# A gated quantized product in front of a feed-forward product: the first sixteen products by halves

**Profiler page.** The page is one execution under the profiler, slowest core; times in us unless marked ns, Lnnn a source line. Parts: engine busy times, 40 slices in busy tenths (PEclk is TensorE's granted clock), DMA queues, the critical chain, the costliest instruction groups (busy, mean ns, idle before and its releaser), DMA issues.

```text
span 691.4 us, 8828 instructions
## 1 busy us (share of the span) xinstructions
PE 668.9 (97%) x3210; PEld 309.7 (45%) x3210; DVE 429.3 (62%) x700; ACT 251.5 (36%) x279; POOL 109.7 (16%) x214
## 2 busy tenths in 40 slices
PE   3779999999999999999999999999999999999997
PEld 3534444444444444444444444444444444444443
DVE  4886257597345755566233449968988898665122
ACT  5664445016352443442202247619562221111000
POOL 1361000010000111001000100002032545213121
PEclk9989999999999999999999999999999999999999
DMA  8999937016392976856931547000365794745203
GB/s 306 401 318 260 319 105 268 1 32 137 85 289 45 237 150 156 235 132 149 205 117 44 153 152 241 5 0 2 62 121 103 114 237 87 203 81 130 83 1 121
DMA packets 144406, 101.71 MB, mean 147 GB/s; under 512 B 121584, under 2 KB 121584, under 8 KB 140400
## 3 DMA queue, kind: packets, MB, share of 16 engines
q1 hardware_dynamic: 144224, 101.21, 54.6%
q10 hardware_dynamic: 144, 0.00, 0.0%
HBM read 54.53 MB, written 16.78 MB: 103 GB/s over the span
## 4 chain that ended last, share of the span: by engine, by line
PE 93%; DMA 4%; SPq 1%; ACT 0%; DVE 0%; issue 0%; ACTq 0%; DVEq 0%
PE Y L847 32%; PE Y L820 31%; PE corr L904 14%; PE Y L904 14%; DMA KW<-in_ctx 2%; DMA stage<-in_ctx 2%; PE corr L836 2%; SPq L336 1%; ACT XT L656 0%; ACT XT L617 0%; DVE A1T L1175 0%; PE corr L865 0%; SPq L326 0%; DVE X L1373 0%; PE corr L932 0%
## 5 line engine op out<-in xcount | busy, mean ns | idle before, releaser
L820 PE MATMUL Y<-A,A1T 128*128 128x512 bf16 x1024 | 225.6, 382 | 1.5 <-DVE A1T L1175 1.5
L847 PE MATMUL Y<-KW,XT 128*128 128x512 fp8e4 x1024 | 221.7, 379 | 0.0
L820 PEld LDWEIGHTS Y<-A,A1T 128*128 128x128 bf16 x1024 | 100.8, 99 | 124.2 <-issue 5.7
L847 PEld LDWEIGHTS Y<-KW,XT 128*128 128x128 f16 x1024 | 99.0, 98 | 119.0
L989 DVE BATCH_NORM_STATS2 bn<-X 128x6 f32<-128x512 f32 (+1 forms) x128 | 78.9, 679 | 1.7 <-issue 1.6
L1124 DVE SCALAR_TENSOR_TENSOR X<-Y,par,X 128x512 f32<-128x512 f32 (+1 forms) x32 | 24.0, 751 | 77.6 <-PE Y L847 77.6
L667 ACT ACTIVATE a<-uq,par 128x512 bf16<-128x512 uint8 x32 | 23.1, 721 | 128.3 <-DVE uq L1025 120.8
L1117 DVE SCALAR_TENSOR_TENSOR X<-Y,par,X 128x512 f32<-128x512 f32 x64 | 47.3, 747 | 33.0 <-PE Y L820 33.0
L569 POOL TENSOR_TENSOR X<-X,A 128x512 f32<-128x512 f32 x32 | 48.1, 1521 | 99.9 <-DVE A L1379 57.2
L617 ACT ACTIVATE cq<-stage,par 128x1024 uint8<-128x1024 f32 x44 | 52.3, 1227 | 23.7 <-DVE A L1059 17.0
L684 ACT ACTIVATE hl<-X,w 128x512 f16<-128x512 f32 (+5 forms) x40 | 27.9, 719 | 67.3 <-POOL w L532 35.0
(11 more groups left out here) (109 smaller groups left out, 611.6 us busy)
## 6 DMA issues: line engine op xcount, KB each, us to landing
stage<-in_ctx SPq DMA_DIRECT2D x48, 512.0 KB, 6.2
X<-in_x SPq DMA_DIRECT2D x16, 1024.0 KB, 7.3
out<-X SPq DMA_DIRECT2D x15, 1024.0 KB, 5.0
KW<-in_ctx SPq DMA_DIRECT2D x16, 512.0 KB, 9.4
KW<-in_L_ffn_kernel SPq DMA_DIRECT2D x2, 2048.0 KB, 10.5
XT<-hl SPq DMA_TRANSPOSE x37, 3.4
A1T<-a SPq DMA_TRANSPOSE x32, 3.9
out<-X SPq DMA_DIRECT2D x1, 512.0 KB, 2.6
```

The source lines that it names most:

```text
L820: last = nc.tensor.matmul(Y[y % 4][:, :], A1T[:, t, m, :], A2[:, C % 2, t, :], start=(t == 0), stop=(t == KT - 1))
L847: last = nc.tensor.matmul(Y[q % 4][:, :], XT[:, p, t // UK, h, t % UK, :], KW[:, t, q * W:(q + 1) * W], start=(t == 0 and h == 0), stop=(t ...
```

**Old kernel.**

| what | before |
| --- | --- |
| median time of 3 runs | 692.73 us |
| the profiled execution's own time | 693.13 us |
| its span | 691.4 us |
| PE busy | 668.9 us (97%) |
| DVE / ACT / POOL busy | 429.3 / 251.5 / 109.7 us |
| chain that ended last, by engine | PE 93%, DMA 4%, SPq 1% |
| HBM read / written | 54.53 / 16.78 MB |

**Task.**

```python
def fake_quant(x, scale, zp):
    q = jnp.clip(jnp.round(x / scale + zp), 0.0, 255.0)
    return (q - zp) * scale

# x: (2, 1024, 2048) f32, ctx: (2, 2048, 2048) f32, kernel: (2048, 2048) bool
x = x + tanh(g_xattn) * matmul(fake_quant(layernorm(x), s1, z1), fake_quant(ctx, s2, z2))
x_n = layernorm(x)
x_ei = concatenate([x_n[..., :1638], -4 * x_n[..., 1638:]], axis=-1)
x = x + tanh(g_ffn) * scale * einsum("bsi,if->bsf", x_ei, kernel)
```

**Patch.** The order of the first sixteen products changes; the first product and those of column chunk 1 with tiles 0 and 1 are made in two halves of 8 matmuls each, and the halves wait for one granule at a time. Four products are open at once. The warming products are 24 and 16 in place of 50 behind the first turn. Granules 14 and 15 are loaded before x5. ScalarE centers tiles 1 and 2 ahead of later granules, and VectorE evicts tiles, rounds them and takes products in another order against its statistics; GpSimd's granules are spread otherwise over the tiles.

```diff
--- before.py
+++ after.py
@@ -214,8 +214,8 @@
         half = MT // 2
 
 
-        first_groups = [(0, 0), (0, 1), (0, 2), (1, 0), (1, 1), (1, 2), (0, 3), (1, 3), (0, 4), (1, 4), (0, 5), (1, 5),
-                        (0, 6), (0, 7), (1, 6), (1, 7)]
+        first_groups = [(0, 0), (0, 1), (0, 2), (1, 2), (1, 0), (1, 1), (0, 3), (0, 4), (1, 3), (0, 5), (1, 4), (0, 6),
+                        (0, 7), (1, 5), (1, 6), (1, 7)]
         PE_TURNS = 3
         flipped = corr[:, 2:4, :].rearrange("p c n -> p (c n)").bitcast(BF16).rearrange("p (t q) -> p t q", q=P)
         ident = a1[:, 0, 0:P]
@@ -365,7 +365,7 @@
                     .then_inc(xt_turned[q % 2], 16)
 
 
-            for name in ("x0 g0 g1 g2 g3 x1 g4 g5 g6 g7 x2 g8 g9 x3 g10 g11 x4 g12 g13 x5 g14 g15 x6 x7").split():
+            for name in ("x0 g0 g1 g2 g3 x1 g4 g5 g6 g7 x2 g8 g9 x3 g10 g11 x4 g12 g13 g14 g15 x5 x6 x7").split():
                 (load_x if name[0] == "x" else load_ctx)(int(name[1:]))
             for L in range(PE_TURNS, MT):
                 turn_tile(L)
@@ -540,7 +540,7 @@
                     nc.gpsimd.tensor_scalar(A2[:, 1, (g - NG) * GK:(g - NG + 1) * GK, :], cq(g, g % 4), 1.0, pc(N2),
                                             ALU.mult, ALU.add).then_inc(a2_pool, 1)
 
-            beside_tile = {1: (8, 9), 2: (10,), 3: (11, 12, 13), 4: (14, 15)}
+            beside_tile = {1: (8,), 2: (9, 10, 11), 3: (12,), 4: (13, 14, 15)}
             for L in range(MT):
                 rstd1(L, L % 2, 4 * L)
                 pool_center(*beside_tile.get(L, ()))
@@ -691,13 +691,12 @@
             scale(2, 3)
             act.wait_ge(center_ready, 1)
             tile_center(0)
-            scale(4, 5, 6, 7, 8, 9)
+            scale(4, 5, 6, 7)
             tile_center(1)
-            scale(10, 11, 12, 13)
+            scale(8, 9, 10, 11)
             tile_center(2)
-            tile_center(3)
-            scale(14, 15)
-            for L in range(4, MT):
+            scale(12, 13, 14, 15)
+            for L in range(3, MT):
                 tile_center(L)
             scale(*range(16, 28))
             quantized(3)
@@ -800,26 +799,29 @@
         def _(pe):
             pe.wait_ge(const_ready, CONSTS)
 
-            def product1(b, c, m):
+            def product1(b, c, m, first=0, end=KT):
                 C, y, L = b * NC + c, g1(b, c, m), b * MT + m
 
 
-                if m:
-                    pe.wait_ge(*a2(NG * (C + 1)))
-                if b == 0:
-                    pe.wait_ge(a1_turned[m % 2], a1_turns(m) + 16)
-                else:
-                    for q in (NC - 2, NC - 1):
-                        pe.wait_ge(a1_turned[q % 2], a1_turns(L, q) + 16)
-                if y >= 4:
-
-                    pe.wait_ge(y_taken, y - 3)
-                for t in range(KT):
-                    if m == 0 and t % GK == 0:
+                granular = m == 0 or (b == 0 and c < 2 and end - first < KT)
+                if first == 0:
+                    if not granular:
+                        pe.wait_ge(*a2(NG * (C + 1)))
+                    if b == 0:
+                        pe.wait_ge(a1_turned[m % 2], a1_turns(m) + 16)
+                    else:
+                        for q in (NC - 2, NC - 1):
+                            pe.wait_ge(a1_turned[q % 2], a1_turns(L, q) + 16)
+                    if y >= 4:
+
+                        pe.wait_ge(y_taken, y - 3)
+                for t in range(first, end):
+                    if granular and t % GK == 0:
                         pe.wait_ge(*a2(NG * C + t // GK + 1))
                     last = nc.tensor.matmul(Y[y % 4][:, :], A1T[:, t, m, :], A2[:, C % 2, t, :],
                                             start=(t == 0), stop=(t == KT - 1))
-                last.then_inc(y_ready, 1)
+                if end == KT:
+                    last.then_inc(y_ready, 1)
 
             def column_sums(C):
 
@@ -868,17 +870,24 @@
             pe.wait_ge(c_scaled, 1)
             keep_warm(80)
             turn(0)
-            pe.wait_ge(*a2(5))
-            keep_warm(50)
-            for c, m in first_groups:
+            keep_warm(24)
+            product1(0, 0, 0, 0, KH)
+            keep_warm(16)
+            product1(0, 0, 0, KH, KT)
+            turn(1)
+            column_sums(0)
+            product1(0, 0, 1)
+            product1(0, 1, 0, 0, KH)
+            turn(2)
+            product1(0, 1, 1, 0, KH)
+            for c, m in ((0, 2), (1, 2)):
                 product1(0, c, m)
-                if (c, m) == (0, 0):
-                    turn(1)
-                    column_sums(0)
-                if (c, m) == (0, 1):
-                    turn(2)
-                if (c, m) == (1, 2):
-                    column_sums(1)
+            for m in range(2):
+                product1(0, 1, m, KH, KT)
+            column_sums(1)
+            for c, m in first_groups[6:]:
+                product1(0, c, m)
+
             def product_s(i, k, j):
 
                 n = i * NOP + k
@@ -1184,42 +1193,43 @@
 
             stats_of(0)
             centers()
-            centered(0)
+            centered(0, 1)
             tile_round(0)
-            centered(1, 2, 3)
+            centered(2, 3)
             stats_of(1)
+            put_tile(0)
+            centered(4)
+            tile_round(1)
+            centered(5, 6, 7)
             gains()
-            put_tile(0)
-            centered(4, 5)
-            tile_round(1)
-            centered(6, 7)
             betas(0)
             stats_of(2)
+            put_tile(1)
             betas(1)
+            first_takes(0)
+            tile_round(2)
             stats_of(3)
-            put_tile(1)
-            tile_round(2)
-            tile_round(3)
             stats_of(4)
             put_tile(2)
+            first_takes(1)
             betas(2)
+            tile_round(3)
             tile_round(4)
-            first_takes(0)
             stats_of(5)
             betas(3)
-            tile_round(5)
-            first_takes(1, 2)
             stats_of(6)
             betas(4)
-            tile_round(6)
-            first_takes(3, 4)
+            tile_round(5)
+            first_takes(2, 3)
             stats_of(7)
             betas(5)
+            tile_round(6)
+            first_takes(4, 5)
+            betas(6)
             tile_round(7)
-            first_takes(5)
-            betas(6)
-            first_takes(6, 7)
+            first_takes(6)
             betas(7)
+            first_takes(7)
             for i in range(8, 2 * MT):
                 first_takes(i)
                 if first_groups[i] == (0, MT - 1):
```

**Outcome.** Run time went down by 0.9%.

The changed kernel takes 686.32 us (median of 6 runs, 685.07 to 688.02) against 692.63 us (6 runs, 691.94 to 693.15): ratio 0.991, 95% interval 0.9895 to 0.9925, or 6.3 us. The profiled execution took 685.58 us, with a span of 683.9 us.

A forecast was written before the change was run, and what follows sets the result against it. The prediction took TensorE, busy 97% of the span, to bound the kernel once the opening is over. Its terms 8.6 - 2.1 - 0.5 = 6.0 us took 692.7 to 686.7 us, range 683.5 to 690.5.

The forecast's parts named there:

- ScalarE centers tile 1 ahead of granules 8 and 9: Opening, ScalarE: no wait for those granules' arrival at 25.94 us; tile 1 centered near 24.5 instead of 30.4 us.
- The first product at 20.6 instead of 26.5 us: Opening, TensorE: the first half product needs only four granules and tile 0, so it can start at about 20.6 us.
- the forecast 2.2 us: TensorE, ahead of the first half product: 24 warming products were to take some 2.2 us.
- A new idle of about 2 us behind turn 2: TensorE: the next half product needs a bank that VectorE frees only after evicting tile 2; about 2 us idle.
- products without gap: TensorE, behind the new idle: no further waits, second column sums start near 51.6 us, 8.6 us before 60.26.
- The idle lets the clock fall, 2.1 us: TensorE, behind the new idle: the clock probably falls again; two thirds of the earlier 3.1 us counted, 2.1 us lost.
- The turned tiles 3 to 7 cost another 0.5 us: Tiles turned by DMA arrive with only 1 to 3 us to spare, which may cost TensorE 0.5 us.
- the opening: TensorE up to the second column sums: they start near 51.6 instead of 60.26 us, a gain of 8.6 us.

**Why the forecast came out, and which of its steps did not.**

**The main cause.** Tile 2 of x is ready for its products in A1T about 4 us earlier, since ScalarE and VectorE both handle it earlier in their lists, and behind it TensorE has 3.5 products instead of four, at the full clock. VectorE's copy of tile 2 into A1T ends at 39.08 us (37.92 + 1.16) with the change; before it ended at 43.36 us:

```profile
42.13 1.23 DVE L1175 COPY A1T<-corr 128x2048 bf16<-128x2048 bf16 x1 [1.15 <-PE corr L865]
```

The start of the second column sums on TensorE is the point to read, since from there to the end of the span every trace shows 631.1 to 631.4 us. Before the change they start at 60.26 us, after it at 52.71 us. The 7.55 us part as follows; "turn 2" is the transposition of tile 2 on TensorE, and "filled" means that warming products, whose result nobody reads, stood in the idle time around it, which keeps the clock at full behind it. The last column is the kernel before, measured beside each:

| kernel | second sums start | median time | before, beside it |
| --- | --- | --- | --- |
| before | 60.26 us | 692.14 us | |
| before, filled | 57.61 us | 690.37 us | 692.14 us |
| lists of ScalarE, GpSimd, SyncE and VectorE changed, filled | 53.84 us | 686.79 us | 691.84 us |
| all changed, filled | 52.73 us | 685.85 us | 692.14 us |
| all changed | 52.71 us | 686.32 us | 692.63 us |

- The clock behind turn 2: 60.26 - 57.61 = 2.65 us in the traces, 1.8 us in the medians.
- The orders of the engines that feed TensorE: 57.61 - 53.84 = 3.8 us in the traces, 3.3 us in the medians (each gain against the kernel before beside it). This is the largest part.
- The halves, the new order and the earlier start on TensorE: 53.84 - 52.73 = 1.1 us, 1.2 us in the medians.

The last part holds something more that no run parts off. Every kernel with TensorE's old list shows another stretch at a low clock, behind its first idle time (3.69 us before), and the fills around turn 2 left it there; with the change it is gone. The two rows are stretches of 2 us, with TensorE's busy time first and the granted clock third from the end; the first is the kernel with all lists but TensorE's changed, filled, the second the change:

```profile
22.00:24.00 2.00, 2.00 (x22) 2.00 (x20) 2.00 (x4) 1.87 (x2) 0.00 (x0) 0.50 0.99 374
```

```profile
22.00:24.00 2.00, 1.98 (x22) 1.17 (x21) 2.00 (x4) 1.87 (x2) 0.00 (x0) 1.00 0.98 372
```

The 50 warming products of the first took 4.59 us, where 48 behind turn 2 in the filled change took 2.84 us. In the kernel with TensorE's old list turn 2 started 0.6 us later than in the filled change (36.49 against 35.91 us), and what share of the 1.1 us comes from this is open.

**ScalarE centers tile 1 ahead of granules 8 and 9 (pieces of ctx of 256 rows), so turns come earlier: right, but only half of the mechanism.** The trace shows tile 1 centered from 22.5 instead of 28.4 us. Alone, with VectorE's list as before, this and the new lists of GpSimd and SyncE gave 1.0 us (691.12 us): turn 2 started 3.6 us earlier, and TensorE then waited 4.24 us for its eviction, since VectorE rounded tile 3 and took statistics of tile 4 first, and had itself waited 2.61 us for GpSimd ahead of that rounding. VectorE's new list alone gave nothing (692.19 against 691.84 us), because turn 2 still waited for ScalarE until 41.06 us. Together, on TensorE's old list, they gave 4.5 us (687.6 against 692.14 us). A tile passes both engines, and the later of the two sets its time. Which of the two other lists, GpSimd's or SyncE's, has a share in this was not tried.

**The first product at 20.6 instead of 26.5 us: right, and worth little.** It starts at 20.4 us. The 24 warming products ahead of it took 1.50 instead of the forecast 2.2 us, since the rate taken for them was that of the 50 before the change, which ran for the most part at a granted clock of 0.55 and 0.60. But of this lead little is left at turn 2, which starts at 35.90 us, and at 36.11 us with whole products that begin at 24.86 us. ScalarE ends the centering of tile 2 only near 35.8 us, so no lead of TensorE brings turn 2 ahead of that; with whole products it then follows the second product without a wait. What the lead buys is the one half product of column 1 that fits in ahead of tile 2, 8 matmuls or 13.81 / 8 = 1.73 us, less 0.62 us in which a later product waits for a granule of GpSimd: 1.1 us, as the table has it.

**A new idle of about 2 us behind turn 2: the mechanism right, the term too small.** It was 3.09 us. The statistics of tile 4 on VectorE ended near 38.0 us, and the eviction of tile 2 (37.92 us, 1.16 us long) and the take that frees the bank (39.00 us, 0.73 us long) had to follow. The forecast also had "products without gap" behind it, where TensorE waited 0.61 us for a granule that GpSimd centers (0.71 us more stood ahead of turn 2). So the second sums came at 52.71 instead of 51.6 us: 1.1 us too optimistic. The steps that missed are the length of the chain over VectorE behind turn 2 and the wait for GpSimd, which the forecast put at nothing. Its own terms don't quite meet either: turn 2 done near 36.9 us, 2 us idle and 3.5 products of 3.46 us make 51.0 us, not 51.6.

**The idle lets the clock fall, 2.1 us: wrong in the profiled execution, and too large in the median.** The forecast took it for likely that the clock, granted at 0.66 from 40 to 50 us before, would fall again behind the new idle. In the trace after it holds 1.00 through 3.09 us of idle time. In the six runs the mean clock is 0.995 to 1.0: two kept 1.0, the profiled one among them, three show 0.998, and the slowest (688.02 us) is the one with 0.995. Filled, the kernel took 685.61 to 686.14 us. The medians of the two differ by 0.5 us, which is within the intervals, so what the clock costs in the median is an estimate of 0 to 0.7 us (686.32 us less the 685.58 us of the profiled execution); why the clock held through this idle time is open. The Trainium skill, page "TensorE: Matmul & The Clock Gate", section "Part 1: The HAM clock gate", says that this is a gate with two states, 1.2 and 2.4 GHz, that activity releases, and that the count of slow matmuls differs between runs of one kernel. By that rule, stretches at 0.50 and at 1.00 are its two states, and the trace agrees: with all lists but TensorE's changed, the granted clock is 0.50 from 42 to 44 us and 1.00 from 44 us on. The same section gives 215.7 ns from start to start of matmuls of 512 columns at the higher clock. The trace agrees: 64 of them behind turn 2 in the filled kernel before took 13.81 us, or 215.8 ns each.

**The turned tiles 3 to 7 cost another 0.5 us: not there.** TensorE waits for nothing behind 46 us, and the stretch from the second sums to the end is as long as before, within 0.05 us.

**The sum.** The forecast was 6.0 us, the medians show 6.3 us. That they lie so close is partly luck, as its misses cancel: the opening was 1.1 us too good, and the clock's and the tiles' terms of 2.1 and 0.5 us were not paid in the profiled execution, which makes the 7.5 us between the two traces. The medians lie closer together: the profiled execution of the kernel before (693.13 us) was 0.5 us slower than its median, and that of the change (685.58 us) 0.7 us faster than its own.

**What to carry to other kernels.**

Where a tile passes through several hand-ordered engines, move it ahead in all of their lists: the lists of ScalarE, GpSimd and SyncE without VectorE's turned a wait for ScalarE into one for VectorE (1.0 us), VectorE's without them gave nothing, all together gave 4.5 us. An earlier start buys only the work that can be done ahead of the next thing waited for, here half a product of 1.73 us out of 4.5 us of lead. And to part an order's gain from the clock's, fill the idle gaps of both kernels with products that nobody reads, and look that no low clock is left elsewhere; four such lines of code told 2.65 us from 3.8 and 1.1 us.

**What the runs showed of the hardware that had not been expected.**

An idle time of one length does not always have the same consequence for the clock. Idle gaps of 2.48 us (all lists but TensorE's changed) and of 2.45 and 1.48 us (before) were followed by stretches at 0.50, and one of 3.09 us in the profiled execution of the change by 1.00 throughout. Two profiles of what stands around turn 2, the change's and the one before, each in 2 us steps (the stretch and its length, busy time of TensorE and its weight loads, VectorE, ScalarE and GpSimd, then the granted clock, the DMA share and GB/s):

```profile
38.00:40.00 2.00, 0.00 (x0) 0.13 (x2) 2.00 (x5) 1.88 (x2) 1.80 (x4) 1.00 1.03 415
40.00:42.00 2.00, 1.95 (x10) 0.88 (x10) 1.65 (x2) 1.90 (x3) 1.89 (x3) 1.00 1.05 438
```

```profile
42.00:44.00 2.00, 0.52 (x3) 0.25 (x3) 1.87 (x3) 2.00 (x4) 0.54 (x3) 0.67 1.00 417
44.00:46.00 2.00, 2.00 (x6) 0.62 (x5) 2.00 (x5) 2.00 (x3) 1.88 (x2) 0.50 1.48 368
```

The first fence is the change, with TensorE idle from 38 to 40 us and the clock at 1.00 behind it; the second is the kernel before, with 0.67 and then 0.50 behind shorter gaps. What sets this is not shown. It also shows in the spread: the kernel before took 689.78 to 693.21 us in 23 runs, and 690.08 to 690.64 us in 10 runs with the gaps filled. A profile's own execution is one draw of this, and a price read from it (3.1 us from four products that took 16.92 us, 2.65 us when filled) can be well above what the median pays (1.8 us).
